# Scatter six tiles behind its gather, with rings of twelve, in both mixture loops

**Profile.** How to read it: one execution, slowest core, us unless ns; L and a number is a source line. 1 busy time by engine, 2 the same in 40 slices (tenths; PEclk the granted TensorE clock), 3 DMA queues, 4 the chain that set the end, 5 groups by cost and what they waited for, 6 DMA issues and landing times. The chain is left out here.

```text
span 3074.5 us, 73508 instructions
## 1 busy us (share of the span) xinstructions
PE 2411.1 (78%) x31207; PEld 1690.7 (55%) x31207; DVE 1566.4 (51%) x3747; ACT 994.6 (32%) x1934; POOL 675.6 (22%) x816
## 2 busy tenths in 40 slices
PE   7999889997676530888989898988888868856665
PEld 4666666666655210255656565655566747555553
DVE  4555555554622567364555464636363722584333
ACT  3343443433122530324343434343434332301111
POOL 1000101000044400141313140404040300204553
PEclk9898998987599765789999999999999985556555
DMA  3000000000111102000000000000000011000113
GB/s 142 8 8 1 8 8 5 1 1 1 66 34 34 61 21 120 31 3 19 6 19 6 19 6 19 6 19 6 16 6 2 7 41 46 2 28 29 37 36 104
DMA packets 43654, 79.45 MB, mean 26 GB/s; under 512 B 6116, under 2 KB 27372, under 8 KB 40516
## 3 DMA queue, kind: packets, MB, share of 16 engines
q1 hardware_dynamic: 36292, 60.30, 5.6%
q0 software_dynamic: 7040, 14.43, 1.7%
HBM read 48.56 MB, written 26.15 MB: 24 GB/s over the span
## 5 line engine op out<-in xcount | busy, mean ns | idle before, releaser
L2582 POOL TENSOR_TENSOR delta_scaled_beta_k<-delta_scaled_beta_k,delta_decays 128x256 f32<-128x256 f32 x160 | 124.2, 776 | 537.0 <-DVE weights_sb L2683 363.5
L2661 DVE COPY_PREDICATED delta_neg_a_and_p_t<-delta_level_int,bank 128x256 f32<-128x256 uint8 x384 | 179.6, 538 | 88.5 <-PE bank L2204 87.3
L2228 PEld LDWEIGHTS bank<-delta_inverse,delta_neg_a_and_p_t 64*64 64x64 f32 x5120 | 186.7, 152 | 45.7 <-issue 45.2
L2228 PE MATMUL bank<-delta_inverse,delta_neg_a_and_p_t 64*64 64x64 f32 x5120 | 210.0, 240 | 0.0
L2432 ACT ACTIVATE delta_two_less_ax<-bank 128x512 f32<-128x512 f32 x160 | 94.8, 597 | 248.8 <-PE bank L2228 248.7
L303 PE MATMUL bank<-attn_z_self_t,weights_sb 128*128 128x256 f32 x512 | 149.3, 442 | 14.9 <-DVE attn_cross_values L741 11.2
L2204 PE MATMUL bank<-weights_sb,delta_scaled_beta_k 64*64 64x64 f32 x6144 | 127.7, 228 | 40.2 <-DVE delta_neg_a_and_p_t L2661 35.5
L2204 PEld LDWEIGHTS bank<-weights_sb,delta_scaled_beta_k 64*64 64x64 f32 x6144 | 110.4, 140 | 76.5 <-DVE delta_neg_a_and_p_t L2661 52.3
L683 POOL TENSOR_TENSOR attn_probs<-attn_probs,attn_row_sum 128x512 f32<-128x512 f32 x64 | 65.4, 1043 | 390.6 <-DVE attn_row_sum L766 390.6
L312 PE MATMUL bank<-attn_w_value_out,attn_z_self_t 128*64 128x512 f32 x512 | 144.8, 692 | 2.1 <-DVE attn_z_value_out L706 1.4
L2250 PE MATMUL bank<-delta_two_less_ax,delta_inverse_t 64*64 64x64 f32 x4096 | 133.4, 218 | 3.4 <-issue 3.2
(11 more groups left out here) (508 smaller groups left out, 5527.3 us busy)
## 6 DMA issues: line engine op xcount, KB each, us to landing
delta_spikes<-front_drive SPq DMA_DIRECT2D x8, 1024.0 KB, 8.7
weights_sb<-delta_spikes SPq DMA_DIRECT2D x8, 1024.0 KB, 5.0
weights_sb<-in_w_moe_dram SPq DMA_DIRECT2D x1, 4352.0 KB, 15.3
z_rows<-moe_z_all SPq DMA_DIRECT2D x16, 256.0 KB, 2.3
weights_sb<-moe_outs SPq DMA_DIRECT2D x8, 512.0 KB, 7.2
weights_sb<-in_w_delta_dram SPq DMA_DIRECT2D x1, 2816.0 KB, 9.9
weights_sb<-in_ctx_tok_dram SPq DMA_DIRECT2D x8, 264.0 KB, 5.6
attn_x_channels<-in_x_dram SPq DMA_DIRECT2D x8, 256.0 KB, 3.0
```

What stands on the lines that cost most here:

```text
L2228: last = pe.matmul(out_[rows(sg), u], AP[rows(sg), hp, eo, b4, 0, :], X[rows(sg), hp, u], start=False, stop=True, skip_group_check=True)
L2582: pool.tensor_tensor(r_[:, :, 0, :], r_[:, :, 0, :], a_[:, :, 1, 0:1].to_broadcast([128, T // (2 * c), c]), ALU.mult)
L2661: last = dve.copy_predicated(second(AP[:, hp, eo, :, :, :].rearrange("p b i n -> p (b i) n"), c), m_, PAIR[hp % 2][eo][:, :].rearrange("p ...
```

**Old kernel.**

| what | value |
|---|---|
| median of 3 runs | 3083.59 us (3073.1 to 3083.61) |
| profiled execution: time, span | 3076.32 us, 3074.5 us |
| busy share of the span | PE 78%, DVE 51%, ACT 32%, POOL 22% |
| mean granted TensorE clock | 0.815 |
| first loop, 852 to 980 us | PE busy 94.39 of 128 us, POOL 63.58, granted clock 0.94, DMA share 0.12 |
| second loop, 2800 to 3020 us | PE busy 151.52 of 220 us, POOL 118.97, granted clock 0.59, DMA share 0.12 |
| chain that ended last | gather of `moe_z_sorted` 3% of the span, its largest entry |

**Task.**

```python
# layer 0: x + _L0_ffn_ref(_layernorm(x))
routing_indices = jnp.argmax(jnp.einsum('sbh,eh->sbe', z, router_w), axis=-1)
for e in range(8):
    mask = (routing_indices == e)[..., None]
    xe = jnp.where(mask, z, 0.0)
    g = jnp.einsum('sbh,ih->sbi', xe, gate_w[e])     # 352 wide
    u = jnp.einsum('sbh,ih->sbi', xe, up_w[e])
    out = out + jnp.where(mask, jnp.einsum('sbi,hi->sbh', silu(g) * u, down_w[e]), 0.0)
...
# layer 1: x + _L1_ffn_ref(_layernorm(x))
z = _layernorm(x, ln_g, ln_b)
probs = softmax(jnp.einsum('bth,he->bte', z, rW) + rb)
topv, topi = jax.lax.top_k(probs, 2)                 # weights w, normed to sum 1
hid = gelu(jnp.einsum('bth,ehf->btef', z, W1) + b1)  # 256 wide
outs = jnp.einsum('btef,efh->bteh', hid, W2) + b2
x + jnp.sum(outs * w[..., None], axis=2)
```

**Modification.**

`LAG` goes from 4 to 6 and `RING` from 8 to 12 in both mixtures; `RING` sizes the gathered tiles (`z_sorted`) and the output rows (`out_rows`), with one semaphore for each buffer.

```diff
-        moe1_gathered = [top.enter_context(nc.semaphore(f"moe1_gathered{c}")) for c in range(8)]
+        moe1_gathered = [top.enter_context(nc.semaphore(f"moe1_gathered{c}")) for c in range(12)]
...
         def sparse_moe0():
             NT, E, TL = NT_ALL, E0, TILES0
-            RING, LAG = 8, 4
+            RING, LAG = 12, 6
...
         def sparse_moe1():
             NT, E, TL = NT_ALL, E1, TILES1
-            RING, LAG = 8, 4
+            RING, LAG = 12, 6
```

More of the change, by code:

```diff
@@ L92, in build @@
         spike_rows = nc.dram_tensor("delta_spikes", (NG, 128, HDP, T), F32, kind="Internal").ap()
-        moe1_gathered = [top.enter_context(nc.semaphore(f"moe1_gathered{c}")) for c in range(8)]
-        moe1_scattered = [top.enter_context(nc.semaphore(f"moe1_scattered{c}")) for c in range(8)]
-        moe0_gathered = [top.enter_context(nc.semaphore(f"moe0_gathered{c}")) for c in range(8)]
-        moe0_scattered = [top.enter_context(nc.semaphore(f"moe0_scattered{c}")) for c in range(8)]
+        moe1_gathered = [top.enter_context(nc.semaphore(f"moe1_gathered{c}")) for c in range(12)]
+        moe1_scattered = [top.enter_context(nc.semaphore(f"moe1_scattered{c}")) for c in range(12)]
+        moe0_gathered = [top.enter_context(nc.semaphore(f"moe0_gathered{c}")) for c in range(12)]
+        moe0_scattered = [top.enter_context(nc.semaphore(f"moe0_scattered{c}")) for c in range(12)]
         moe0_loaded, delta_loaded, moe1_loaded = (
```

**Predicted.** It took a 7.25 us ring of two tiles as the bound before and GpSimd after; 68 us plus 42 us saved, less up to 2.6 us a loop, about 106 us net off 3083.59, gave 2977 us, range 2955 to 3010.

**Outcome.** The edit saved 4.2% of the run time.

The kernel with the change took 2952.49 us (median of 4 runs, 2944.92 to 2956.39) against 3078.35 us for the kernel before (4 runs, 3065.66 to 3083.61): a ratio of 0.9584, 95% interval 0.9557 to 0.9611. That is 126 us less. The predicted 2977 us lies 24.5 us above it, and the range began at 2955, 2.5 us above it.

A forecast was written before the change was run, and what follows sets the result against it.

The forecast's parts named there:

- What bounds the loops before: Both loops: a ring from out rows through scatter, gather and transpose takes 7.25 us for two tiles, 3.63 us a tile.
- What bounds them after: Both loops: GpSimd's time for one scatter and one gather becomes the bound, at about 2.58 us a tile.
- The sum: Second loop saves 68 us, first loop 42, less up to 2.6 us a loop at the tail: about 106 us net.
- a longer tail: End of each loop: two more scatters after the last gather cost up to 2.6 us a loop.
- The way to a slower kernel: Both loops: closer gathers and scatters delay landings by over 7 us, time ends near 3105 us; chance of slower 0.01.
- The slack: Ring with four tiles: 10.2 us against 7.25, so a landing may come 3 us later than now.

**Why the prediction was wrong.**

The main cause of the outcome: each gather stood in GpSimd's queue behind a scatter that had to wait for its rows, so the loop went round a ring (rows written, scatter, next gather, landing, transpose, rows written) of 7.3 to 8 us on average that held two tiles. The change from a lag of four to six puts four tiles into that ring, and the wait of scatters for rows in the second loop fell from 92.3 to 4.7 us. That it is the lag is shown: with the lag of six and eight buffers the kernel took 2958.55 us, with the lag of four and twelve buffers 3082.03, against 3076.86 for the kernel before.

- **What bounds the loops before** (a ring of 7.25 us with two tiles a turn): right. With a lag of three the ring holds one tile, and the second loop went at 7.35 us a tile. But the 3.63 us a tile that follows was matched with 3.55, a mean with the loop's start in it, where gathers go out without a scatter between them. Behind the start it was 3.68, and 3.97 in the first loop.
- **What bounds them after** (GpSimd at 2.56 to 2.58 us a tile for a gather and a scatter): right for the steady part, 2.57 us in both loops. With the gathers replaced by plain fetches of consecutive rows on SyncE's queue the second loop fell from 182.9 to 126.4 us. The first fell from 105.9 to 103.6 only: there TensorE stands right behind, with a turn of 2.44 us, as the prediction had assumed (no slower than 2.49).
- **The sum** (68 + 42 us less, minus 2.6 us a loop for a longer tail, 105 in all): too small by 19 us, and this is the step that failed. The loops gave 77.0 and 46.8, and the rest of the span took the same (2661.9 and 2661.8 us). Another 5 us of the 24.5 between 2977 and 2952.49 lie in the starting time: 3083.59 was the median of three runs, and with a fourth it is 3078.35.
  - *The steady pace was charged to every tile.* The time before, 248.2 and 140.2 us, was read from the trace with its head start in it, but the time after was formed as 70 x 2.58 and 38 x 2.58 with none. The first six spacings hold no scatter and take 1.27 us each (7.64 us in all in the second loop). 6 x 1.27 + 64 x 2.57 gives 172.1 us, and 173.0 was measured; 6 x 1.27 + 32 x 2.57 gives 89.9, and 93.3 was measured, with a stop of 3.69 us before the first scatter in between. This made 12 of the 19 us.
  - *The tail was charged only to the kernel after.* From last gather to last scatter it was 11.7 and 12.5 us before, 9.9 and 12.6 after, not 2.6 longer each. Before, scatters behind the last gather of the second loop waited 2.15, 2.90 and 1.15 us for their rows; after, there are two scatters more, and only two of the seven waited, 1.07 and 0.51 us. This made the other 7 us.
  - A sum over the whole loop has neither fault: GpSimd issues 71 gathers and 71 scatters whatever the lag, 71 x 2.57 = 182.5 us, and 182.9 was measured from first gather to last scatter. It leaves out waits for rows: in the first loop 39 x 2.57 gives 100.2, and 105.9 was measured, as GpSimd waited 3.69 us for the first rows and 0.54 to 1.64 us for each of the last five. It would have given 130 us less in all, against 124.
- **The way to a slower kernel** (gathers and scatters closer together delay each other's landings by over 7 us): did not happen. The longest landing of a gather was 4.0 us after and 3.8 before, at a median of 2.5 in both, though the DMA engines' share in the second loop rose from 0.13 to 0.18.
- **The slack** (with four tiles in the ring a landing may come 3 us later): right in kind, too small in size. It counted TensorE's turn at the low clock, 2.85 us from transpose to rows; after the change the median in the second loop was 1.71, so the ring takes about 6.1 us and the slack is about 4.2, an estimate from these numbers. The trace shows the same: the scatters of the steady part began 4.67 us (median) after their rows were written, where 0.57 is the least. With a lag of five it was 2.1 us. There landings of 3.9 and 4.2 us, with the slow turn of TensorE that followed, stopped the queue, and the gathers took 8.2 and 5.9 us more.

The Trainium skill, DMA: Bandwidth & Descriptors, Anatomy of one DMA, puts a DMA issued by GpSimd at about 2.0 us fixed plus bytes / 436e3. An estimate by that page for the 65,536 bytes of a tile is 2.15 us; the trace shows 2.5 us at the median, so the trace's number is the one to use. How much of the 2.5 us is fixed no run here shows, since all tiles have one size.

**What to carry to other kernels.**

Where one in-order queue both fetches work and stores results, write down the ring that its order makes (store waits for result, next fetch behind the store, landing, work, result) and divide its length by the number of tiles in it; deepen the lag until that falls under the queue's own time per tile, with slack for the longest landings seen. Buffers alone gave nothing here. A lag above six was not tried; since GpSimd no longer waited in the steady part, little is left for it. For the gain, count the whole loop on both sides, head and tail too: a time read from a trace has them in it, a pace times a count does not. What then bounds the second loop here is GpSimd's issue of two indirect DMAs a tile. The run that took the gathers away from it gained 52 us, with plain fetches that a correct kernel can't use as they are.

**What the runs showed of the hardware.**

The granted clock went with the waiting. With less idle time the second loop's clock rose from 0.59 to 0.86 (1 is 2.4 GHz, 0.5 is 1.2), and the median transpose fell from 475 to 328 ns. From transpose to rows the median fell from 2.84 to 1.71 us. Past GpSimd's pace this bought slack and no time. With a lag of three the first loop fell from 0.92 to 0.64, and there TensorE's part of the ring grew from 2.68 to 4.48 us in one turn of each kernel, and the ring's mean from 7.95 to 9.2 us: 45 us in 35 turns. GpSimd's time for an indirect gather did not change with the lag: 0.97 us at the median with lags of three to six, while the DMA engines' share in the second loop went from 0.07 to 0.18, and 0.30 us of issue between two.
